# Node stage of a gated graph layer: batch norm applied by GpSimd to groups of rows before the transposes

## The chip, the cores and the metric

One core of a Trainium2 chip runs the whole program in one launch. The metric is the time of the kernel on the device, in microseconds; each time is the median of several runs.

## What is computed

The input is `x`, 50000 rows of 256 floats, and 25000 edges with two weights each. The reference, cut to what matters:

```python
h0 = maximum(layernorm(x), 0)                      # per row
h  = (h0 - mean(h0, axis=0)) * rsqrt(var(h0, axis=0) + eps) * gamma + beta
a_in  = segment_sum((h @ W_in  + b_in )[src] * w_in [:, None], dst)
a_out = segment_sum((h @ W_out + b_out)[dst] * w_out[:, None], src)
xi = concatenate((a_in, a_out), 1) @ W_x2i + b_x2i   # 50000 x 512
hh = h @ W_h2h                                       # 50000 x 512
i_i, i_n = split(xi, 2, 1); h_i, h_n = split(hh, 2, 1)
gate, new = sigmoid(i_i + h_i), tanh(i_n + h_n)
out = x + new + gate * (h - new)
```

## The kernel before

The kernel has three stages. The first one loads all rows once, takes the layer norm of each and the batch statistics of the 256 columns, while DMAs write zeros over the array `pre_gates` in DRAM (50000 rows of 512 floats and some more). The edge stage gathers rows for 196 tiles of 128 edges, projects them and adds the sums into `pre_gates` with indirect DMAs. The node stage, which the change is about, takes 98 groups of 512 rows (128 partitions, 4 rows in each; the last group is 112 partitions with 3 rows) in pairs of two rows per partition, 196 pairs in all. For each pair ScalarE makes `h0` from `x`, TensorE transposes it and multiplies it by `W_h2h`, which is scaled by the batch norm's factor ahead of the stage, with a further product of two constant rows for the batch norm's offset and `b_x2i`. VectorE adds the row of `pre_gates`, ScalarE takes the tanh of the sum (the sigmoid is a tanh of half its argument), and VectorE mixes `h` and `new` in three operations. GpSimd applies the batch norm to `h0` in place, once the transposes have read it, in two operations, and adds `x` to the mixed rows in a third. The order in each engine is fixed: VectorE does step a of the mix of pair k-2, the addition of pair k-1, step b of k-2, the low half of the transposed rows of k+1, and step c of k-2.

Of the kernel before, what the change touches and what calls it, by code (L numbers as in the profile page):

```python
# [33 lines left out]
P = 128  # L34
# [19 lines left out]
def build(nc, x, src, dst, w_in_edge, w_out_edge, gamma, beta, W_in, b_in, W_out, b_out, W_x2i, b_x2i, W_h2h, out):  # L54
# [39 lines left out]
    with ctx:  # L94
# [10 lines left out]
        pick2 = sb("pick2", [P, P], F32R)  # L105
# [13 lines left out]
        bx_row = sb("bx_row", [1, H2])  # L119
# [7 lines left out]
        const4 = sb("const4", [P, 3, H2], F32R)  # L127
# [7 lines left out]
        A_rows = sb("A_rows", [P, 2, D])  # L135
        C_rows = sb("C_rows", [P, 2, D])
# [9 lines left out]
        vec4 = [spare[k][0:4, :] for k in range(3)]  # L146
# [34 lines left out]

        pres = sb("pres", [P, SLOTS, ROWS, H2])

        pres_flat = pres[:, :, :, :].rearrange("p b r f -> p (b r f)")
        zeros = pres_flat[:, 0:CLEAR * H2]
# [6 lines left out]
        results = [g[:, 2 * k:2 * k + 2].rearrange("p b d f -> p (b d) f") for k in range(2)]  # L192
# [11 lines left out]
        vec_ps, rows_ps = (bank[4], bank[6], bank[7]), bank[5]  # L204
# [18 lines left out]
        zeros_set = sem("zeros_set")  # L223
# [22 lines left out]
        x3_in = [sem(f"x3_in_{b}") for b in range(SLOTS)]  # L246
        pre_in = [sem(f"pre_in_{b}") for b in range(SLOTS)]
        out_stored = [sem(f"out_stored_{b}") for b in range(2)]
# [21 lines left out]
        def over_groups3(engine, step):  # L270

            for b in range(SLOTS):
                step(b, 0, b)
            with engine.Fori(1, BODIES - 1) as i:
                for b in range(SLOTS):
                    step(i * SLOTS + b, i, b)
            for group in range((BODIES - 1) * SLOTS, GROUPS):
                step(group, group // SLOTS, group % SLOTS)

# [20 lines left out]
        UNIT = SLOTS * GATE_SETS  # L300
# [3 lines left out]
        def over_pairs(engine, step):  # L304

            for pos in range(2 * UNIT):
                step(Pair(0, pos))
            with engine.Fori(1, UNITS) as i:
                for pos in range(2 * UNIT):
                    step(Pair(i, pos))  # L310
            for pos in range(2 * (GROUPS - UNITS * UNIT)):
                step(Pair(UNITS, pos))

        class Pair:


            def __init__(self, unit, pos):
                groups, self.q = divmod(pos, 2)
                self.unit, self.pos = unit, pos
                self.group, self.index = unit * UNIT + groups, unit * (2 * UNIT) + pos  # L320
                self.turn, self.slot = unit * GATE_SETS + groups // SLOTS, groups % SLOTS
# [21 lines left out]
        def _(sp):  # L343
# [23 lines left out]
            def load3(what, group, b):  # L367
                n_p, n_r = size(group)
                rows, full, rest, loaded = (xs, x_full, x_rest, x3_in) if what == "x" else (pres, pre_full, pre_rest, pre_in)
                if n_p == P:  # L370
                    sp.dma_start(flat(rows[:, b]), full[:, bass.ds(group, 1), :].rearrange("p a f -> p (a f)")).then_inc(loaded[b], 16)
                else:
                    sp.dma_start(flat(rows[0:n_p, b, 0:n_r]), rest).then_inc(loaded[b], 16)

            def store3(group, turn, b):
                n_p, n_r = size(group)
                result = results[b % 2]
                if n_p == P:
                    sp.dma_start(out_full[:, bass.ds(group, 1), :].rearrange("p a f -> p (a f)"), flat(result)).then_inc(out_stored[b % 2], 16)
                else:  # L380
                    sp.dma_start(out_rest, flat(result[0:n_p, 0:n_r])).then_inc(out_stored[b % 2], 16)

            def nodes3(group, turn, b):
                sp.wait_ge(summed, group * 2 + 2)
                following = not isinstance(group, int) or group + SLOTS < GROUPS
                if following:
                    load3("x", group + SLOTS, b)
                store3(group, turn, b)
                if following:
                    load3("pre", group + SLOTS, b)  # L390
            for group in range(SLOTS):
                load3("x", group, group)
            for d in range(2):
                sp.wait_ge(scattered[d], 16 * TILES)
            for group in range(SLOTS):
                load3("pre", group, group)
            over_groups3(sp, nodes3)
            for b in range(2):
                sp.wait_ge(out_stored[b], 16 * len(range(b, GROUPS, 2)))
# [3 lines left out]
        def _(pool):  # L403
            nc.gpsimd.memset(zeros, 0.0).then_inc(zeros_set, 1)

            pool.wait_ge(zeros_set, 1)
            for k in range(CLEARS_AHEAD):
                pool.dma_start(pre_by_p[:, k * CLEAR * H2:(k + 1) * CLEAR * H2], zeros).then_inc(pre_cleared[k], 16)
# [8 lines left out]
            nc.gpsimd.memset(ones[:], 1.0).then_inc(pool_const, 1)  # L417

# [9 lines left out]
            pool.dma_start(bx_row[:], b_x2i.rearrange("(o n) -> o n", o=1)).then_inc(weights_in, 16)  # L428


            with pool.Fori(1, CLEARS // CLEARS_AHEAD) as i:
                for k in range(CLEARS_AHEAD):
                    pool.wait_ge(pre_cleared[k], i * 16)
                    pool.dma_start(pre_by_p[:, bass.ds((i * CLEARS_AHEAD + k) * (CLEAR * H2), CLEAR * H2)],  # L434
                                   zeros).then_inc(pre_cleared[k], 16)
            for k, (r, n) in enumerate(REST_CLEARS):
                pool.dma_start(pre_by_p[:, r * H2:(r + n) * H2], zeros[:, 0:n * H2]).then_inc(rest_cleared, 16)
# [35 lines left out]
            def scale_rows(p):  # L473
                pool.wait_ge(h3T_ready, p.index + 1)
                h = hs[0:p.parts, p.slot, p.j0:p.j1, :]
                nc.gpsimd.tensor_tensor(h, h, A_rows[0:p.parts, 0:p.rows, :], ALU.mult).then_inc(bn_scaled, 1)  # L476

            def shift_rows(p):
                pool.wait_ge(bn_scaled, p.index + 1)
                h = hs[0:p.parts, p.slot, p.j0:p.j1, :]  # L480
                nc.gpsimd.tensor_tensor(h, h, C_rows[0:p.parts, 0:p.rows, :], ALU.add).then_inc(bn_h_ready, 1)  # L481

            def finish(p):
                pool.wait_ge(mixed, p.index + 1)
# [20 lines left out]
        def _(act):  # L505
# [3 lines left out]
            def relu_rows(group, b, j0, j1):  # L509
                n_p, _ = size(group)  # L510
                for j in range(j0, j1):
                    ins = nc.scalar.activation(hs[0:n_p, b, j, :], xs[0:n_p, b, j, :], ACT.Relu,  # L512
# [11 lines left out]
            def relu1(group, b):  # L524
                act.wait_ge(ln_ready, group + 1)
                before(act, hT_ready, group, SLOTS)
                relu_rows(group, b, 0, size(group)[1]).then_inc(h_ready, 1)
# [19 lines left out]
            def save_constants():  # L547
                for k in range(3):
                    save_constant(k)
                act.wait_ge(rows_T, 1)  # L550
                for j in range(2):
# [70 lines left out]
            def relu3(p):  # L622
                act.wait_ge(x3_in[p.slot], p.turn * 16 + 16)
                before(act, summed, p.index, 2 * SLOTS)
                relu_rows(p.group, p.slot, p.j0, p.j1).then_inc(h3_ready, 1)
# [11 lines left out]
            def pair(p):  # L637
                if p.shifted(1).there:
                    save_hi3(p.shifted(1))
                if p.shifted(2).there:  # L640
                    relu3(p.shifted(2))
                if p.shifted(-1).there:
                    tanh(p.shifted(-1))
            for k in range(2):
# [7 lines left out]
        def _(dve):  # L652
# [14 lines left out]
            link(v.memset(pick2[:].bitcast(F32), 0.0))  # L667
            v.memset(pick2[0:2, :].bitcast(F32), 1.0)
# [83 lines left out]
            dve.wait_ge(weights_in, 14 * 16)  # L752
# [143 lines left out]
            link(constant(OUT))  # L896
            constant(2).then_inc(spare_used, 1)
# [20 lines left out]
            def operands(p):  # L918
                gates = gates_ps[p.gates][0:p.parts, 0:p.rows, :]
                return hs[0:p.parts, p.slot, p.j0:p.j1, :], gates[:, :, 0:D], gates[:, :, D:H2]  # L920
# [12 lines left out]
            def mix_c(p):  # L933
                h, _, new = operands(p)
# [214 lines left out]
```

## Time and profile before

| what | value |
|---|---|
| measured time, median of 3 runs | 2457.25 us (2452.89 to 2457.93) |
| the profiled execution: its time, its span | 2449.6 us, 2448.0 us |
| TensorE matmul, busy | 2183.4 us (89%) |
| VectorE, busy | 2167.8 us (89%) |
| GpSimd, busy | 1804.4 us (74%) |
| ScalarE, busy | 1551.6 us (63%) |
| from 1720 to 2420 us (700 us): TensorE, VectorE, ScalarE, GpSimd busy | 698.8, 667.6, 477.7, 700.0 us |
| in the same stretch: share of the DMA engines, rate | 78%, 278 GB/s |
| from 0 to 500 us: share of the DMA engines, rate | 88%, 331 GB/s |

The last scatter of the edge stage lands at 1704.6 us, so the node stage has the last 743 us of the span. Consecutive operations of one engine overlap in the records by some tenths of a microsecond or less, so that the pace of an engine is read from start to start and not from the length of one record. PE is TensorE, DVE is VectorE, ACT is ScalarE, POOL is GpSimd. L487 is line 487 of the kernel.

### The profile page before, as it was taken

The numbers are of one execution on the slowest core, as the hardware profiler recorded it, in microseconds if no ns is written. First come the engines' busy times: TensorE is split into PE (matmuls) and PEld (weight loads), VectorE is DVE, ScalarE is ACT, GpSimd is POOL, SyncE is SP. The second block draws the span as 40 slices with busy tenths as digits, with TensorE's granted clock in tenths as the row PEclk, the third lists the DMA queues.
The fourth block names the chain that finished last, engine by engine and source line by source line (L and its number), as shares of the span: only waits on it lengthen the run. The fifth ranks groups of instructions, "written<-read, shape, count | busy, mean of one in ns | idle before, by whom it ended". The sixth has DMA issues, their size and how long they took to land.

```text
span 2448.0 us, 43529 instructions
## 1 busy us (share of the span) xinstructions
PE 2183.4 (89%) x10237; PEld 1676.0 (68%) x10237; DVE 2167.8 (89%) x7509; ACT 1551.6 (63%) x3058; POOL 1804.4 (74%) x1496
## 2 busy tenths in 40 slices
PE   3555554899999999999999999997999999999998
PEld 2444443577777777777777777775888888888886
DVE  3888887899999999999999999994999999999998
ACT  1666664566666666666666666665666666666665
POOL 3111112488888888888888888886999999999999
PEclk8555555999999999999999999999999999999999
DMA  8999996477777777777777778777777777777776
GB/s 330 398 398 400 403 399 251 101 125 124 123 124 124 124 123 124 124 124 123 123 125 124 123 123 125 123 124 137 247 284 278 275 278 279 283 282 280 276 275 228
DMA packets 147618, 516.21 MB, mean 211 GB/s; under 512 B 20844, under 2 KB 21624, under 8 KB 122616
## 3 DMA queue, kind: packets, MB, share of 16 engines
q0 software_dynamic: 90336, 259.32, 50.8%
q1 hardware_dynamic: 57240, 256.43, 29.2%
q8 instruction: 14, 0.23, 0.0%
q14 instruction: 28, 0.23, 0.0%
HBM read 258.68 MB, written 256.98 MB: 211 GB/s over the span
## 4 chain that ended last, share of the span: by engine, by line
DMA 36%; POOL 30%; issue 14%; DVE 13%; ACT 4%; PE 2%; SPq 1%; POOLq 0%; DVEq 0%; ACTq 0%
DMA pre_gates<-pres,rows_u 27%; POOL hs L481 10%; POOL hs L476 10%; DMA xs<-in_x 8%; POOL pres L444 6%; POOL pre_gates L458 2%; ACT hs L512 2%; DVE ln_stats L724 2%; POOL g L487 2%; DVE e_stats L805 1%; DVE out_lo L792 1%; DVE in_lo L787 1%; DVE junk L831 1%; ACT gT_hi L596 1%; DVE gT_lo L783 1%
## 5 line engine op out<-in xcount | busy, mean ns | idle before, releaser
L458 POOL DMA_INDIRECT pre_gates<-pres,rows_u x392 | 620.4, 1583 | 141.1 <-issue 115.9
L444 POOL DMA_INDIRECT pres<-in_x,gather_cols x392 | 385.4, 983 | 161.0 <-DMA pre_gates<-pres,rows_u 97.8
L512 ACT ACTIVATE hs<-xs,ln_b,ln_r 128x256 f32<-128x256 f32 (+1 forms) x782 | 416.1, 592 | 73.5 <-DMA xs<-in_x 73.5
L994 PE MATMUL psum<-ident,hs 128*128 128x128 f32 (+1 forms) x782 | 191.4, 426 | 179.8 <-ACT hs L512 179.7
L1026 PE MATMUL psum<-M_hi,gT_hi 128*128 128x512 f32 x784 | 326.8, 417 | 0.0
L1026 PE MATMUL psum<-Wh_hi,gT_hi 128*128 128x512 f32 (+1 forms) x782 | 311.3, 398 | 0.0
L1028 PE MATMUL psum<-M_hi,gT_lo 128*128 128x512 f32 x784 | 310.6, 396 | 0.0
L1027 PE MATMUL psum<-M_lo,gT_hi 128*128 128x512 f32 x784 | 309.6, 395 | 0.0
L1027 PE MATMUL psum<-Wh_lo,gT_hi 128*128 128x512 f32 (+1 forms) x782 | 309.6, 396 | 0.0
L1028 PE MATMUL psum<-Wh_hi,gT_lo 128*128 128x512 f32 (+1 forms) x782 | 308.2, 394 | 0.0
L994 PEld LDWEIGHTS psum<-ident,hs 128*128 128x128 f32 (+1 forms) x782 | 153.1, 223 | 218.5 <-issue 153.5
L434 POOL DMA_DIRECT2D pre_gates<-pres x94 | 50.0, 532 | 327.2 <-DMA pre_gates<-pres 327.2
L564 ACT COPY pres<-psum 128x512 f32<-128x512 f32 x196 | 115.0, 586 | 256.0 <-DVE in_lo L787 252.0
L476 POOL TENSOR_TENSOR hs<-hs,A_rows 128x512 f32<-128x512 f32 x196 | 266.5, 1360 | 6.4 <-PE psum L1107 6.4
L481 POOL TENSOR_TENSOR hs<-hs,C_rows 128x512 f32<-128x512 f32 x196 | 265.8, 1356 | 0.3
L487 POOL TENSOR_TENSOR g<-hs,xs 128x512 f32<-128x512 f32 x196 | 264.7, 1351 | 0.8 <-DVE hs L936 0.8
L1037 PEld LDWEIGHTS psum<-merge,g 128*128 128x128 f32 x1568 | 236.5, 191 | 37.2 <-issue 1.3
L915 DVE TENSOR_TENSOR psum<-psum,pres 128x1024 f32<-128x1024 f32 x196 | 239.7, 1223 | 18.3 <-DMA pres<-pre_gates 15.6
L1037 PE MATMUL psum<-merge,g 128*128 128x128 f32 x1568 | 239.4, 275 | 0.0
L584 ACT ACTIVATE g<-pres,e_b,e_r 128x256 f32<-128x256 f32 x392 | 237.0, 606 | 0.9 <-DVE e_b L822 0.9
L630 ACT CAST gT_hi<-psum 128x512 fp32r<-128x512 f32 x196 | 114.7, 585 | 154.5 <-PE psum L1107 153.1
L635 ACT ACTIVATE psum<-psum 128x1024 f32<-128x1024 f32 x196 | 196.6, 1003 | 20.7 <-DVE psum L915 18.9
(148 smaller groups left out, 5331.5 us busy)
## 6 DMA issues: line engine op xcount, KB each, us to landing
pre_gates<-pres POOLq DMA_DIRECT2D x98, 1024.0 KB, 7.5
xs<-in_x SPq DMA_DIRECT2D x194, 512.0 KB, 5.3
pres<-pre_gates SPq DMA_DIRECT2D x97, 1024.0 KB, 6.9
out<-g SPq DMA_DIRECT2D x97, 512.0 KB, 4.8
pres<-in_x,gather_cols POOLq DMA_INDIRECT x392, 3.7
pre_gates<-pres,rows_u POOLq DMA_INDIRECT x392, 4.9
Wx<-in_L_gnn_W_x2i POOLq DMA_DIRECT2D x2, 512.0 KB, 8.4
xs<-in_x SPq DMA_DIRECT2D x2, 336.0 KB, 6.6
```

Of the source, the lines that this page charges most:

```text
L444: nc.gpsimd.indirect_dma_start(out=xg[d][t % SLOTS], out_offset=None, in_=x, in_offset=bass.IndirectOffsetOnAxis(ap=gather_cols[:, t, d:d ...
L458: nc.gpsimd.indirect_dma_start(out=pre, out_offset=bass.IndirectOffsetOnAxis(ap=rows_u[:, t % SLOTS, d:d + 1], axis=0), in_=pre_new[d][t % ...
L476: nc.gpsimd.tensor_tensor(h, h, A_rows[0:p.parts, 0:p.rows, :], ALU.mult).then_inc(bn_scaled, 1)
L481: nc.gpsimd.tensor_tensor(h, h, C_rows[0:p.parts, 0:p.rows, :], ALU.add).then_inc(bn_h_ready, 1)
L487: nc.gpsimd.tensor_tensor(results[p.slot % 2][0:p.parts, p.j0:p.j1, :], hs[0:p.parts, p.slot, p.j0:p.j1, :], xs[0:p.parts, p.slot, p.j0:p. ...
L512: ins = nc.scalar.activation(hs[0:n_p, b, j, :], xs[0:n_p, b, j, :], ACT.Relu, bias=ln_b[0:n_p, bass.ds(group, 1), j], scale=ln_r[0:n_p, b ...
L915: v.tensor_tensor(gates, gates, pres[0:p.parts, p.slot, p.j0:p.j1, :], ALU.add).then_inc(gates_in, 1)
L994: ins = transpose(hT_ps1[b][c][:, j * n_p:(j + 1) * n_p], hs[0:n_p, b, j, c * P:(c + 1) * P], ident[0:n_p, 0:n_p])
L1026: mm(to, left_hi, right_hi, start=first, stop=False)
L1027: mm(to, left_hi, right_lo, start=False, stop=False)
L1028: return mm(to, left_lo, right_hi, start=False, stop=last)
L1037: ins = mm(gT_ps[b % 2][:, d, c, :], g[:, b, d, c * P:(c + 1) * P], merge[:, b, d, :], start=True, stop=True)
```

## The change

In the node stage GpSimd applies the batch norm to a whole group (up to four rows of each partition in one operation) before TensorE transposes it, and adds `x` to whole groups too. `W_h2h` is then used without the batch norm's factor, with the gate's half alone halved. The offset of the batch norm is in `h` itself, and `b_x2i` is written into `pre_gates` by the DMAs that wrote zeros, so the product with the constant rows is gone from every row. Buffers are added in memory that the earlier stages leave free: eight for `x` instead of four, six for `h`, four for results instead of two; ScalarE makes `h0` six pairs ahead instead of two. The rows of `pre_gates` of a group are loaded as soon as the fourth group ahead of it has been added. The mix writes to the result's buffer and no longer in place. In the diff `blank` is the old `zeros`, and the loop of the node stage over groups runs two groups beyond the last for the stores.

```diff
-        results = [g[:, 2 * k:2 * k + 2].rearrange("p b d f -> p (b d) f") for k in range(2)]
+        def groups_in(tile):
+            dims = " ".join("abcd"[:len(tile.shape) - 1])
+            flat_tile = tile[:].rearrange(f"p {dims} -> p ({dims})")
+            return [flat_tile[:, k:k + ROWS * D].rearrange("p (r f) -> p r f", r=ROWS) for k in range(0, flat_tile.shape[1], ROWS * D)]
+
+        results = groups_in(g) + groups_in(merge) + [more_results[:]]
+        x3 = groups_in(xs) + groups_in(Wx) + groups_in(Wh) + groups_in(edge_rows)
+        h3 = groups_in(hs) + groups_in(M)
...
+            def load3(what, g3):
+                if what == "x":
+                    rows, full, rest, loaded = x3[g3.x_slot], x_full, x_rest, x3_in[g3.x_slot]
                 else:
-                    sp.dma_start(flat(rows[0:n_p, b, 0:n_r]), rest).then_inc(loaded[b], 16)
-
-            def store3(group, turn, b):
-                n_p, n_r = size(group)
-                result = results[b % 2]
-                if n_p == P:
-                    sp.dma_start(out_full[:, bass.ds(group, 1), :].rearrange("p a f -> p (a f)"), flat(result)).then_inc(out_stored[b % 2], 16)
+                    rows, full, rest, loaded = pres[:, g3.slot], pre_full, pre_rest, pre_in[g3.slot]
...
+            def nodes3(g3):
+
+                if g3.shifted(4).there and g3.there:
+                    sp.wait_ge(gates_in, g3.index * 2 + 2)
+                    load3("pre", g3.shifted(4))
+                if g3.shifted(-2).there:
+                    sp.wait_ge(summed, g3.index - 1)
+                    store3(g3.shifted(-2))
+                    if g3.shifted(6).there:
+                        load3("x", g3.shifted(6))
...
-            nc.gpsimd.memset(zeros, 0.0).then_inc(zeros_set, 1)
-
-            pool.wait_ge(zeros_set, 1)
-            for k in range(CLEARS_AHEAD):
-                pool.dma_start(pre_by_p[:, k * CLEAR * H2:(k + 1) * CLEAR * H2], zeros).then_inc(pre_cleared[k], 16)
+            pool.dma_start(blank_rows, b_x2i.rearrange("(q r n) -> q r n", q=1, r=1).to_broadcast([P, CLEAR, H2])).then_inc(bias_in, 16)
...
+            pool.wait_ge(blank_set, 1)
+            for k in range(CLEARS_AHEAD):
+                pool.dma_start(pre_by_p[:, k * CLEAR * H2:(k + 1) * CLEAR * H2], blank).then_inc(pre_cleared[k], 16)
...
-            def scale_rows(p):
-                pool.wait_ge(h3T_ready, p.index + 1)
-                h = hs[0:p.parts, p.slot, p.j0:p.j1, :]
-                nc.gpsimd.tensor_tensor(h, h, A_rows[0:p.parts, 0:p.rows, :], ALU.mult).then_inc(bn_scaled, 1)
-
-            def shift_rows(p):
-                pool.wait_ge(bn_scaled, p.index + 1)
-                h = hs[0:p.parts, p.slot, p.j0:p.j1, :]
-                nc.gpsimd.tensor_tensor(h, h, C_rows[0:p.parts, 0:p.rows, :], ALU.add).then_inc(bn_h_ready, 1)
-
-            def finish(p):
-                pool.wait_ge(mixed, p.index + 1)
-                if p.q == 0:
-                    before(pool, out_stored[p.slot % 2], p.turn * 2 + p.slot // 2, 1, 16)
-                nc.gpsimd.tensor_tensor(results[p.slot % 2][0:p.parts, p.j0:p.j1, :], hs[0:p.parts, p.slot, p.j0:p.j1, :],
-                                        xs[0:p.parts, p.slot, p.j0:p.j1, :], ALU.add).then_inc(summed, 1)
-
-            def pair(p):
-                if p.shifted(1).there:
-                    scale_rows(p.shifted(1))
-                if p.shifted(-3).there:
-                    finish(p.shifted(-3))
-                if p.shifted(1).there:
-                    shift_rows(p.shifted(1))
-            scale_rows(FIRST)
-            shift_rows(FIRST)
-            over_pairs(pool, pair)
-            for k in (-2, -1, 0):
-                finish(LAST.shifted(k))
+            def rows3(g3, buffers, slot):
+                return buffers[slot][0:g3.parts, 0:g3.rows, :]
+
+            def scale_rows(g3):
+                pool.wait_ge(h3_ready, g3.index * 2 + 2)
+                h = rows3(g3, h3, g3.h_slot)
+                nc.gpsimd.tensor_tensor(h, h, A_rows[0:g3.parts, 0:g3.rows, :], ALU.mult).then_inc(bn_scaled, 1)
+
+            def shift_rows(g3):
+                pool.wait_ge(bn_scaled, g3.index + 1)
+                h = rows3(g3, h3, g3.h_slot)
+                nc.gpsimd.tensor_tensor(h, h, C_rows[0:g3.parts, 0:g3.rows, :], ALU.add).then_inc(bn_h_ready, 1)
+
+            def finish(g3):
+                pool.wait_ge(mixed, g3.index * 2 + 2)
+                result = rows3(g3, results, g3.slot)
+                nc.gpsimd.tensor_tensor(result, result, rows3(g3, x3, g3.x_slot), ALU.add).then_inc(summed, 1)
+
+            def nodes3(g3):
+                if g3.shifted(1).there:
+                    shift_rows(g3.shifted(1))
+                if g3.shifted(-2).there:
+                    finish(g3.shifted(-2))
+                if g3.shifted(2).there:
+                    scale_rows(g3.shifted(2))
+            scale_rows(Group(0, 0))
+            shift_rows(Group(0, 0))
+            scale_rows(Group(0, 1))
+            over_groups3(pool, nodes3, 2)
...
+                act.wait_ge(x3_in[p.x_slot], p.x_turn * 16 + 16)
+                before(act, diff_ready, p.index, 2 * len(h3))
+                relu_rows(p.group, h3[p.h_slot], x3[p.x_slot], p.j0, p.j1).then_inc(h3_ready, 1)
...
+                if p.shifted(6).there:
+                    relu3(p.shifted(6))
...
+            dve.wait_ge(bias_in, 16)
+            v.tensor_scalar(blank_rows[:, :, 0:D], blank_rows[:, :, 0:D], 0.5, None, ALU.mult).then_inc(blank_set, 1)
...
+                if k % 3 == 2:
+                    v.tensor_scalar(scaled[k][:, 0:D], raw[:, 0:D], 0.5, None, ALU.mult)
+                    v.tensor_copy(scaled[k][:, D:H2], raw[:, D:H2]).then_inc(scaled_ready, 1)
+                    continue
...
+                return results[p.slot][0:p.parts, p.j0:p.j1, :], gates[:, :, 0:D], gates[:, :, D:H2]
 
             def mix_a(p):
-                h, _, new = operands(p)
+                mix, _, new = operands(p)
                 dve.wait_ge(gates_ready, p.index + 1)
-                dve.wait_ge(bn_h_ready, p.index + 1)
-                v.tensor_tensor(h, h, new, ALU.subtract).then_inc(diff_ready, 1)
+                if p.q == 0:
+                    before(dve, out_stored[p.slot], p.turn, 1, 16)
+                v.tensor_tensor(mix, h3[p.h_slot][0:p.parts, p.j0:p.j1, :], new, ALU.subtract).then_inc(diff_ready, 1)
 
             def mix_b(p):
-                h, gate, _ = operands(p)
+                mix, gate, _ = operands(p)
                 dve.wait_ge(diff_ready, p.index + 1)
-                v.scalar_tensor_tensor(h, gate, 1.0, h, ALU.add, ALU.mult).then_inc(gated_ready, 1)
+                v.scalar_tensor_tensor(mix, gate, 1.0, mix, ALU.add, ALU.mult).then_inc(gated_ready, 1)
 
             def mix_c(p):
-                h, _, new = operands(p)
+                mix, _, new = operands(p)
                 dve.wait_ge(gated_ready, p.index + 1)
-                v.scalar_tensor_tensor(h, h, 0.5, new, ALU.mult, ALU.add).then_inc(mixed, 1)
+                v.scalar_tensor_tensor(mix, mix, 0.5, new, ALU.mult, ALU.add).then_inc(mixed, 1)
...
-                pe.wait_ge(h3_ready, p.index + 1)
+                pe.wait_ge(bn_h_ready, p.group + 1)
...
-                        ins = transpose(hT_ps3[p.half][:, j - p.j0, c, 0:p.parts], hs[0:p.parts, p.slot, j, c * P:(c + 1) * P],
+                        ins = transpose(hT_ps3[p.half][:, j - p.j0, c, 0:p.parts], h3[p.h_slot][0:p.parts, j, c * P:(c + 1) * P],
...
-                    mm(to, pick2[:, 0:p.parts], const4[:, 2, :], start=True, stop=False)
                     for c in range(KC):
                         ins = exact3(to, hT_hi[:, p.buf, j - p.j0, c, 0:p.parts], hT_lo[:, p.buf, j - p.j0, c, 0:p.parts],
-                                     Wh_hi[:, c, :], Wh_lo[:, c, :], False, c == KC - 1)
+                                     Wh_hi[:, c, :], Wh_lo[:, c, :], c == 0, c == KC - 1)
```

## Rows read from the trace of the kernel before

**Rows 1.** Timeline of GpSimd from 2425 us: start, length, engine, line, operation, tiles, shapes.

```profile
2428.74 1.35 POOL L487 TENSOR_TENSOR g<-hs,xs 128x512 f32<-128x512 f32 x1
2429.99 1.36 POOL L481 TENSOR_TENSOR hs<-hs,C_rows 128x512 f32<-128x512 f32 x1
...
2434.99 0.81 POOL L476 TENSOR_TENSOR hs<-hs,A_rows 112x256 f32<-112x256 f32 x1
2435.69 1.37 POOL L487 TENSOR_TENSOR g<-hs,xs 128x512 f32<-128x512 f32 x1
```

**Rows 2.** Chain of waits from 2425 us: start, length, what it was.

```profile
2425.62 1.15 DVE psum L915
...
2432.60 1.15 DVE psum L915
```

**Rows 3.** Timeline of TensorE from 2107 us, columns as in rows 1.

```profile
2107.76 0.39 PE L1116 MATMUL psum<-const,pick 128*128 128x512 f32 x1
2107.99 0.39 PE L1026 MATMUL psum<-Wh_hi,gT_hi 128*128 128x512 f32 x1
```

More of the change, by code:

```diff
@@ L104, in build @@
         ones = sb("ones", [P, P])
-        pick2 = sb("pick2", [P, P], F32R)
         dummy_rows = sb("dummy_rows", [P, 2])
@@ L118, in build @@
         bmsg = sb("bmsg", [P, 2, KC])
-        bx_row = sb("bx_row", [1, H2])
         gb = sb("gb", [P, 2, KC])
@@ L126, in build @@
         col4 = sb("col4", [P, 3, KC, 4])
-        const4 = sb("const4", [P, 3, H2], F32R)
+        const4 = sb("const4", [P, 2, H2], F32R)
         bn_mv = sb("bn_mv", [P, KC, 2])
@@ L134, in build @@
         rep = sb("rep", [P, 2, KC, P])
-        A_rows = sb("A_rows", [P, 2, D])
-        C_rows = sb("C_rows", [P, 2, D])
+        A_rows = sb("A_rows", [P, ROWS, D])
+        C_rows = sb("C_rows", [P, ROWS, D])
         xs = sb("xs", [P, SLOTS, ROWS, D])
@@ L145, in build @@
         scaled, spare4 = spare[0:6], spare[6][0:4, :]
-        vec4 = [spare[k][0:4, :] for k in range(3)]
+        vec4 = [spare[k][0:4, :] for k in range(2)]
         ln_stats = sb("ln_stats", [P, SLOTS, ROWS, 6])
@@ L180, in build @@
         s4 = sb("s4", [P, SLOTS, 2, P], F32R)
+        more_results = sb("more_results", [P, ROWS, D])
         pres = sb("pres", [P, SLOTS, ROWS, H2])
         pres_flat = pres[:, :, :, :].rearrange("p b r f -> p (b r f)")
-        zeros = pres_flat[:, 0:CLEAR * H2]
+        blank = pres_flat[:, 0:CLEAR * H2]
+        blank_rows = blank.rearrange("p (r f) -> p r f", r=CLEAR)
         NEW = pres_flat.shape[1] - 2 * SLOTS * H2
@@ L190, in build @@
         pre_new = [[pres_flat[:, NEW + (d * SLOTS + b) * H2:NEW + (d * SLOTS + b + 1) * H2] for b in range(SLOTS)] for d in range(2)]
-        results = [g[:, 2 * k:2 * k + 2].rearrange("p b d f -> p (b d) f") for k in range(2)]
+        def groups_in(tile):
[5 more added lines that the diff above has]
+        h3 = groups_in(hs) + groups_in(M)
+        assert len(results) == SLOTS and len(x3) == 2 * SLOTS and len(h3) == 6
         hT_hi, hT_lo = gT_hi, gT_lo
@@ L202, in build @@
         hT_ps1 = [[bank[2 * s + c] for c in range(KC)] for s in range(SLOTS)]
-        vec_ps, rows_ps = (bank[4], bank[6], bank[7]), bank[5]
+        vec_ps, rows_ps = (bank[4], bank[6]), bank[5]
         idx_ps = bank[0][:, 0:2 * P].rearrange("p (d r) -> p d r", d=2)
@@ L222, in build @@
         x_in = [sem(f"x_in_{b}") for b in range(SLOTS)]
-        zeros_set = sem("zeros_set")
+        blank_set, bias_in = sem("blank_set"), sem("bias_in")
         rest_cleared = sem("rest_cleared")
@@ L244, in build @@
         scattered = [sem(f"scattered_{d}") for d in ("in", "out")]
-        x3_in = [sem(f"x3_in_{b}") for b in range(SLOTS)]
+        x3_in = [sem(f"x3_in_{b}") for b in range(2 * SLOTS)]
         pre_in = [sem(f"pre_in_{b}") for b in range(SLOTS)]
-        out_stored = [sem(f"out_stored_{b}") for b in range(2)]
+        out_stored = [sem(f"out_stored_{b}") for b in range(SLOTS)]
         h3_ready, h3T_ready, h3T_hi, h3T_lo, own_ready, gates_in, gates_ready = sems(
@@ L268, in over_groups @@
                 step(group, BODIES, group % SLOTS)
[L270 to L278, printed above, removed]
         AHEAD = 4
@@ L298, in is_tile @@
             return not isinstance(t, int) or 0 <= t < TILES
-        UNIT = SLOTS * GATE_SETS
+        UNIT = 2 * SLOTS * GATE_SETS
         UNITS = FULL // UNIT
@@ L307, in over_pairs, with over_groups3, __init__, shifted @@
                 step(Pair(0, pos))
-            with engine.Fori(1, UNITS) as i:
+            with engine.Fori(1, UNITS - 1) as i:
                 for pos in range(2 * UNIT):
                     step(Pair(i, pos))
+            for pos in range(2 * UNIT):
+                step(Pair(UNITS - 1, pos))
             for pos in range(2 * (GROUPS - UNITS * UNIT)):
                 step(Pair(UNITS, pos))
+        def over_groups3(engine, step, more=0):
+            for pos in range(UNIT):
+                step(Group(0, pos))
+            with engine.Fori(1, UNITS - 1) as i:
+                for pos in range(UNIT):
+                    step(Group(i, pos))
+            for pos in range(UNIT):
+                step(Group(UNITS - 1, pos))
+            for pos in range(GROUPS - UNITS * UNIT + more):
+                step(Group(UNITS, pos))
+        class Group:
+            def __init__(self, unit, pos):
+                self.unit, self.pos = unit, pos
+                self.index = unit * UNIT + pos
+                self.turn, self.slot = unit * (UNIT // SLOTS) + pos // SLOTS, pos % SLOTS
+                self.x_turn, self.x_slot = unit * (UNIT // len(x3)) + pos // len(x3), pos % len(x3)
+                self.h_slot = pos % len(h3)
+                self.parts, self.rows = size(self.index)
+                self.there = not isinstance(unit, int) or 0 <= self.index < GROUPS
+            def shifted(self, k):
+                return Group(self.unit, self.pos + k)
         class Pair:
@@ L320, in __init__ @@
                 self.group, self.index = unit * UNIT + groups, unit * (2 * UNIT) + pos
-                self.turn, self.slot = unit * GATE_SETS + groups // SLOTS, groups % SLOTS
+                of = Group(unit, groups)
+                self.turn, self.slot, self.x_turn, self.x_slot, self.h_slot = of.turn, of.slot, of.x_turn, of.x_slot, of.h_slot
                 self.parts, rows = size(self.group)
@@ L365, in _ @@
             sp.wait_ge(spare_used, 1)
-            def load3(what, group, b):
-                n_p, n_r = size(group)
-                rows, full, rest, loaded = (xs, x_full, x_rest, x3_in) if what == "x" else (pres, pre_full, pre_rest, pre_in)
-                if n_p == P:
-                    sp.dma_start(flat(rows[:, b]), full[:, bass.ds(group, 1), :].rearrange("p a f -> p (a f)")).then_inc(loaded[b], 16)
-                else:
-                    sp.dma_start(flat(rows[0:n_p, b, 0:n_r]), rest).then_inc(loaded[b], 16)
@@ L375, in store3 @@
-            def store3(group, turn, b):
-                n_p, n_r = size(group)
-                result = results[b % 2]
-                if n_p == P:
-                    sp.dma_start(out_full[:, bass.ds(group, 1), :].rearrange("p a f -> p (a f)"), flat(result)).then_inc(out_stored[b % 2], 16)
-                else:
[L381 to L390, printed above, removed]
@@ L391, in _ @@
-            for group in range(SLOTS):
-                load3("x", group, group)
+            def load3(what, g3):
+                if what == "x":
+                    rows, full, rest, loaded = x3[g3.x_slot], x_full, x_rest, x3_in[g3.x_slot]
+                else:
+                    rows, full, rest, loaded = pres[:, g3.slot], pre_full, pre_rest, pre_in[g3.slot]
+                if g3.parts == P:
+                    sp.dma_start(flat(rows), full[:, bass.ds(g3.index, 1), :].rearrange("p a f -> p (a f)")).then_inc(loaded, 16)
+                else:
+                    sp.dma_start(flat(rows[0:g3.parts, 0:g3.rows]), rest).then_inc(loaded, 16)
@@ new lines, in store3 @@
+            def store3(g3):
+                result = results[g3.slot]
+                if g3.parts == P:
+                    sp.dma_start(out_full[:, bass.ds(g3.index, 1), :].rearrange("p a f -> p (a f)"),
+                                 flat(result)).then_inc(out_stored[g3.slot], 16)
+                else:
+                    sp.dma_start(out_rest, flat(result[0:g3.parts, 0:g3.rows])).then_inc(out_stored[g3.slot], 16)
+            def nodes3(g3):
[7 more added lines that the diff above has]
+                        load3("x", g3.shifted(6))
@@ L393, in _ @@
+            for group in range(len(x3)):
+                load3("x", Group(0, group))
             for d in range(2):
@@ L395, in _ @@
             for group in range(SLOTS):
[L396 to L399, printed above, removed]
+                load3("pre", Group(0, group))
+            over_groups3(sp, nodes3, 2)
+            for b in range(SLOTS):
+                sp.wait_ge(out_stored[b], 16 * len(range(b, GROUPS, SLOTS)))
         @block.gpsimd
         def _(pool):
-            nc.gpsimd.memset(zeros, 0.0).then_inc(zeros_set, 1)
-            pool.wait_ge(zeros_set, 1)
-            for k in range(CLEARS_AHEAD):
-                pool.dma_start(pre_by_p[:, k * CLEAR * H2:(k + 1) * CLEAR * H2], zeros).then_inc(pre_cleared[k], 16)
+            pool.dma_start(blank_rows, b_x2i.rearrange("(q r n) -> q r n", q=1, r=1).to_broadcast([P, CLEAR, H2])).then_inc(bias_in, 16)
             nc.gpsimd.memset(ident[:], 0.0)
@@ L427, in _ @@
                     pool.dma_start(where[:, c:c + 1], a[c * P:(c + 1) * P].rearrange("(p o) -> p o", o=1)).then_inc(weights_in, 16)
-            pool.dma_start(bx_row[:], b_x2i.rearrange("(o n) -> o n", o=1)).then_inc(weights_in, 16)
             with pool.Fori(1, CLEARS // CLEARS_AHEAD) as i:
@@ L434, in _ @@
                     pool.dma_start(pre_by_p[:, bass.ds((i * CLEARS_AHEAD + k) * (CLEAR * H2), CLEAR * H2)],
-                                   zeros).then_inc(pre_cleared[k], 16)
+                                   blank).then_inc(pre_cleared[k], 16)
             for k, (r, n) in enumerate(REST_CLEARS):
-                pool.dma_start(pre_by_p[:, r * H2:(r + n) * H2], zeros[:, 0:n * H2]).then_inc(rest_cleared, 16)
+                pool.dma_start(pre_by_p[:, r * H2:(r + n) * H2], blank[:, 0:n * H2]).then_inc(rest_cleared, 16)
             GATHERS_AHEAD = SLOTS + 3
@@ L507, in _, with relu_rows @@
             act.wait_ge(M_ready, 2 * KC)
-            def relu_rows(group, b, j0, j1):
+            def relu_rows(group, to, rows, j0, j1):
                 n_p, _ = size(group)
                 for j in range(j0, j1):
-                    ins = nc.scalar.activation(hs[0:n_p, b, j, :], xs[0:n_p, b, j, :], ACT.Relu,
+                    ins = nc.scalar.activation(to[0:n_p, j, :], rows[0:n_p, j, :], ACT.Relu,
                                                bias=ln_b[0:n_p, bass.ds(group, 1), j], scale=ln_r[0:n_p, bass.ds(group, 1), j])
@@ L526, in relu1 @@
                 before(act, hT_ready, group, SLOTS)
-                relu_rows(group, b, 0, size(group)[1]).then_inc(h_ready, 1)
+                relu_rows(group, hs[:, b], xs[:, b], 0, size(group)[1]).then_inc(h_ready, 1)
             over_groups(act, nodes1)
@@ L547, in save_constants @@
             def save_constants():
-                for k in range(3):
+                for k in range(2):
                     save_constant(k)
                 act.wait_ge(rows_T, 1)
-                for j in range(2):
+                for j in range(ROWS):
                     nc.scalar.copy(A_rows[:, j, :], rows_ps[:, 0:D])
@@ L622, in relu3 @@
             def relu3(p):
-                act.wait_ge(x3_in[p.slot], p.turn * 16 + 16)
-                before(act, summed, p.index, 2 * SLOTS)
-                relu_rows(p.group, p.slot, p.j0, p.j1).then_inc(h3_ready, 1)
+                act.wait_ge(x3_in[p.x_slot], p.x_turn * 16 + 16)
+                before(act, diff_ready, p.index, 2 * len(h3))
+                relu_rows(p.group, h3[p.h_slot], x3[p.x_slot], p.j0, p.j1).then_inc(h3_ready, 1)
             def save_hi3(p):
@@ L639, in pair @@
                     save_hi3(p.shifted(1))
-                if p.shifted(2).there:
-                    relu3(p.shifted(2))
+                if p.shifted(6).there:
+                    relu3(p.shifted(6))
                 if p.shifted(-1).there:
                     tanh(p.shifted(-1))
-            for k in range(2):
+            for k in range(6):
                 relu3(FIRST.shifted(k))
@@ L666, in _ @@
             v.memset(s4[:].bitcast(F32), 0.0)
-            link(v.memset(pick2[:].bitcast(F32), 0.0))
-            v.memset(pick2[0:2, :].bitcast(F32), 1.0)
+            dve.wait_ge(bias_in, 16)
+            v.tensor_scalar(blank_rows[:, :, 0:D], blank_rows[:, :, 0:D], 0.5, None, ALU.mult).then_inc(blank_set, 1)
             dve.wait_ge(pool_const, 1)
@@ L751, in _ @@
             ins.then_inc(bn_var, 1)
-            dve.wait_ge(weights_in, 14 * 16)
+            dve.wait_ge(weights_in, 13 * 16)
             dve.wait_ge(bn_std_ready, 1)
@@ L895, in _ @@
             link(constant(IN))
-            link(constant(OUT))
-            constant(2).then_inc(spare_used, 1)
+            constant(OUT).then_inc(spare_used, 1)
             for t in range(1 - AHEAD, 0):
@@ L968, in _ @@
                 ins.then_inc(edgeT_ready, 1)
-            pe.wait_ge(weights_in, 14 * 16)
+            pe.wait_ge(weights_in, 13 * 16)
             for d in range(2):
@@ L1015, in _ @@
                 ins.then_inc(vec_ready, 1)
-            for c in range(KC):
-                mm(vec_ps[2][0:4, :], col4[:, 0, c, :], Wh[:, c, :], start=(c == 0), stop=False)
-            mm(vec_ps[2][0:4, :], ones[0:1, 0:4], bx_row[:], start=False, stop=True).then_inc(vec_ready, 1)
             for k in range(2):
```

1 line of the change is left out of this document (removed).

## Prediction

> In the node stage two engines run without a gap: TensorE is busy for 698.8 of 700 us and GpSimd for all of them, and VectorE follows with 667.6 us. GpSimd starts an operation on 512 floats per partition every 1.25 us [rows 1]; three of them make 3.75 us a pair, which is the pace of the whole stage, and the chain of waits runs through them there.
>
> The change takes work from both. TensorE loses two products with constant rows in each pair, which take 2107.99 - 2107.76 = 0.23 us each from start to start [rows 3], so it falls to about 3.3 us. GpSimd does as many elements in half as many operations. One on 256 floats holds it for 0.70 us, one on 512 for 1.25 us [rows 1], so 256 floats cost 0.55 us and 0.15 us is fixed. An operation on 1024 floats should start the next after 2.35 us, and three of them every two pairs give 3.53 us a pair. VectorE keeps all its operations; where it held the chain, two pairs took 2432.60 - 2425.62 = 6.98 us, 3.49 us each [rows 2]. GpSimd and VectorE are then nearly equal, and as neither hides the other's waits I take 3.60 us a pair: 0.15 us less over 196 pairs is 29 us.
>
> Given back: GpSimd's first two operations now stand before the first transpose, mostly while the last scatter and the first loads land, and the last addition covers a whole group; I give 2 us to both. The clears wait for the bias to arrive and to be halved, some 4 us in a stage with the DMA engines 88% busy, of which I count 2. The edge stage is untouched. So about 25 us come off.
>
> The strongest way to the other side: the transposes now wait for GpSimd, which hands over a whole group at once, so that TensorE and VectorE stall at each group and two engines of nearly one pace never fill the gaps; at 3.85 us a pair the kernel would take about 2480 us.
>
> I predict 2432 us, between 2417 and 2448 us, with chances of 0.90 for faster by over 0.2%, 0.05 for within 0.2% and 0.05 for slower.

## The result and the profile after

The changed kernel takes 2422.48 us (median of 4 runs, 2418.93 to 2425.02), the one before 2456.46 us (4 runs): a ratio of 0.9857 with a 95% interval of 0.984 to 0.9873, 34 us less. The two profiled executions differ by less, 2449.6 against 2425.0 us (spans 2448.0 and 2423.4 us), since the profiled one of before is shorter than each of its timed runs and that of after the longest of its four. The sums below are those of the two traces; the other 9 us are spread between runs. The kernel before, timed anew beside each set of experiments below, took 2454.1 to 2456.5 us, so that a difference of a microsecond or two between sets shows nothing.

The busy time by stretches in the changed kernel's trace, from the window view (columns: stretch, length, busy us of each engine with its instructions, granted clock of TensorE, share of the DMA engines, GB/s):

```profile
0.00:500.00 500.00, 266.41 (x1073) 200.48 (x1074) 384.05 (x1491) 267.83 (x586) 106.34 (x160) 0.60 0.90 336
500.00:1600.00 1100.00, 1095.55 (x5243) 818.86 (x5242) 1010.05 (x4720) 726.99 (x1573) 886.29 (x696) 1.00 0.81 124
1600.00:1720.00 120.00, 99.25 (x455) 74.22 (x454) 77.25 (x326) 69.92 (x142) 89.76 (x61) 0.90 0.76 132
1720.00:2400.00 680.00, 648.46 (x3023) 500.69 (x3024) 670.81 (x949) 478.94 (x752) 665.04 (x281) 0.99 0.86 287
```

In the node stage TensorE is no longer busy all the time (648.5 of 680 us), while VectorE, with 670.8 us, now has the largest busy time and GpSimd the next. The DMA engines are busier than before (86% against 78%) and still not full.

GpSimd in the timeline of the changed kernel, to be read against [rows 1]:

```profile
1899.52 2.40 POOL L511 TENSOR_TENSOR M<-M,A_rows 128x1024 f32<-128x1024 f32 x1
1902.01 2.40 POOL L516 TENSOR_TENSOR M<-M,C_rows 128x1024 f32<-128x1024 f32 x1
1904.35 2.41 POOL L521 TENSOR_TENSOR g<-g,xs 128x1024 f32<-128x1024 f32 x1
1906.71 2.41 POOL L511 TENSOR_TENSOR M<-M,A_rows 128x1024 f32<-128x1024 f32 x1
```

From one scaling (L511) to the next it is 1906.71 - 1899.52 = 7.19 us for a group, 3.59 us a pair. The last addition and the next scaling follow after 2.35 us, but the shift (L516) follows the scaling it depends on after 2.49 us.

VectorE where it leads, in the chain of waits of the changed kernel, against [rows 2]:

```profile
1742.65 1.14 DVE psum L950
...
1746.18 1.14 DVE psum L950
...
1749.70 1.14 DVE psum L950
```

Its own pace is 3.52 us a pair. The median step between two additions of the gates (L950) is 3.52 us and the mean is (2413.21 - 1712.96) / 195 = 3.59 us; before, it was (2438.88 - 1709.52) / 195 = 3.74 us. The product of [rows 3] has no line in the changed trace. What ended the idle time of TensorE (PE, and PEld for its weight loads) and of VectorE from 1800 to 2300 us (us in total, times, longest):

```profile
...
PEld psum L1059 <- issue: 19.8, 76, 0.6
PEld psum L1140 <- POOL hs L516: 17.2, 21, 0.9
PEld psum L1140 <- POOL M L516: 9.2, 12, 0.9
PE psum L1140 <- POOL hs L516: 8.0, 18, 0.5
PEld psum L1140 <- issue: 6.0, 1, 6.0
PE psum L1140 <- issue: 5.6, 1, 5.6
DVE more_results L962 <- issue: 4.7, 1, 4.7
```

Two things are new: short waits of the transposes (L1140) for GpSimd's shift, and one long stop of TensorE and of VectorE that no other engine ended.

### The profile page after: what moved, and what is told of

It reads as the page before. It is cut to its first block, busy times and chain, and to the rows that moved or that the text cites. A ratio compares the mean times of both kernels' runs of the same rounds, so it can differ in the third digit from the quotient of the medians.

```text
span 2423.4 us, 41404 instructions
## 1 busy us (share of the span) xinstructions
PE 2120.8 (88%) x9840; PEld 1602.3 (66%) x9840; DVE 2158.5 (89%) x7506; ACT 1549.8 (64%) x3059; POOL 1758.7 (73%) x1201
## 4 chain that ended last, share of the span: by engine, by line
DMA 35%; POOL 24%; DVE 22%; issue 11%; ACT 4%; PE 2%; SPq 1%; DVEq 0%; POOLq 0%; ACTq 0%
DMA pre_gates<-pres,rows_u 25%; DMA xs<-in_x 8%; POOL pres L476 6%; POOL hs L511 4%; POOL g L521 3%; DVE psum L950 3%; POOL hs L516 3%; ACT hs L544 2%; POOL M L511 2%; POOL pre_gates L490 2%; DVE ln_stats L756 2%; DVE e_stats L841 2%; POOL merge L521 2%; DVE out_lo L828 2%; POOL more_results L521 1%
## 5 line engine op out<-in xcount | busy, mean ns | idle before, releaser
L490 POOL DMA_INDIRECT pre_gates<-pres,rows_u x392 | 616.4, 1572 | 143.1 <-issue 119.8
L1059 PE MATMUL psum<-Wh_hi,gT_hi 128*128 128x512 f32 (+1 forms) x782 | 326.2, 417 | 7.4 <-DVE g L972 2.5
L544 ACT ACTIVATE hs<-xs,ln_b,ln_r 128x256 f32<-128x256 f32 x526 | 275.5, 589 | 3.2 <-DMA xs<-in_x 3.2
L950 DVE TENSOR_TENSOR psum<-psum,pres 128x1024 f32<-128x1024 f32 x196 | 239.8, 1223 | 5.5 <-PE psum L1061 5.5
L756 DVE BATCH_NORM_STATS2 ln_stats<-xs 128x6 f32<-128x256 f32 x391 | 137.0, 413 | 61.8 <-DMA xs<-in_x 61.7
L1059 PEld LDWEIGHTS psum<-Wh_hi,gT_hi 128*128 128x128 f32 (+1 forms) x782 | 147.9, 189 | 57.1 <-issue 26.1
L1059 PEld LDWEIGHTS psum<-M_hi,gT_hi 128*128 128x128 f32 x784 | 147.7, 188 | 35.8 <-ACT pres L596 5.4
```

The source lines that it names most:

```text
L490: nc.gpsimd.indirect_dma_start(out=pre, out_offset=bass.IndirectOffsetOnAxis(ap=rows_u[:, t % SLOTS, d:d + 1], axis=0), in_=pre_new[d][t % ...
L544: ins = nc.scalar.activation(to[0:n_p, j, :], rows[0:n_p, j, :], ACT.Relu, bias=ln_b[0:n_p, bass.ds(group, 1), j], scale=ln_r[0:n_p, bass. ...
L756: ins = v.bn_stats(ln_stats[0:n_p, b, j, :], xs[0:n_p, b, j, :])
L950: v.tensor_tensor(gates, gates, pres[0:p.parts, p.slot, p.j0:p.j1, :], ALU.add).then_inc(gates_in, 1)
L1059: mm(to, left_hi, right_hi, start=first, stop=False)
```

## Experiments

The first four experiments share their chip and the runs of the kernel before, 2455.3 us there (25 runs). The last two ran on two others, where it took 2454.69 us (7 runs) and 2454.06 us (9 runs).

**GpSimd's operations cut in two.** Only the sizes change; the order is that of the change, and `halves` gives rows 0 to 2 and 2 to the end.

```diff
-                nc.gpsimd.tensor_tensor(h, h, A_rows[0:g3.parts, 0:g3.rows, :], ALU.mult).then_inc(bn_scaled, 1)
+                for j0, j1 in halves(g3):
+                    ins = nc.gpsimd.tensor_tensor(h[:, j0:j1, :], h[:, j0:j1, :], A_rows[0:g3.parts, 0:j1 - j0, :], ALU.mult)
+                ins.then_inc(bn_scaled, 1)
...
```

> The changed kernel, with each of GpSimd's three operations on a group cut into two on 512 floats per partition; waits, buffers, order and TensorE's work stay as changed. Theory A (GpSimd set the pace of the node stage, and half as many operations made it faster): GpSimd is back at six starts of 1.25 us per group, 3.75 us a pair instead of 3.59, so the kernel takes some 30 us more than the changed one, 2447 to 2458 us. Rival B (the product that went from TensorE made it faster) and rival C (the deeper buffers did): the kernel stays at 2419 to 2428 us.

It took 2462.13 us (10 runs), a ratio of 1.0027 to before (1.0013 to 1.0042): more than the 2447 to 2458 us that were expected, and slower than the kernel before. Its timeline of GpSimd (x2: two operations):

```profile
1902.82 2.53 POOL L522 TENSOR_TENSOR hs<-hs,C_rows 128x512 f32<-128x512 f32 x2
1905.31 2.52 POOL L530 TENSOR_TENSOR more_results<-more_results,edge_rows 128x512 f32<-128x512 f32 x2
1907.80 2.55 POOL L515 TENSOR_TENSOR hs<-hs,A_rows 128x512 f32<-128x512 f32 x2
1910.42 2.54 POOL L522 TENSOR_TENSOR hs<-hs,C_rows 128x512 f32<-128x512 f32 x2
```

A group takes 1910.42 - 1902.82 = 7.60 us, 3.80 us a pair: six operations at 1.25 us, and 0.1 us more between the scaling and its shift. The other engines' work and the buffers are as changed, and the whole gain is gone. The 0.1 us were not in the expected 3.75 us a pair. That bears out theory A and shows that the deeper buffers and the missing product bring nothing by themselves at that pace.

**The kernel before without the product of constant rows.** It leaves out the batch norm's offset and the bias of the gates.

```diff
-                    mm(to, pick2[:, 0:p.parts], const4[:, 2, :], start=True, stop=False)
...
-                                     Wh_hi[:, c, :], Wh_lo[:, c, :], False, c == KC - 1)
+                                     Wh_hi[:, c, :], Wh_lo[:, c, :], c == 0, c == KC - 1)
```

> The kernel before, with only the products of constant rows left out of the node stage (the offset of the batch norm and the bias are then missing from the gates). Theory A: TensorE has 0.46 us a pair less to do but GpSimd still starts three operations every 3.75 us, so the time is that of the kernel before, 2450 to 2459 us. Rival B: the pace falls with TensorE's, towards VectorE's 3.5 us, and the kernel takes 2415 to 2435 us.

It took 2452.16 us (10 runs), ratio 0.9988 (0.9976 to 1.0). In its trace the mean step of the node stage is 727.2 / 195 = 3.73 us, GpSimd works in all 680 us from 1720 to 2400 us, and TensorE has gaps, by its waits from 1800 to 2300 us:

```profile
PEld psum L1026 <- DVE gT_lo L906: 33.1, 41, 1.0
PE psum L1026 <- DVE hs L936: 31.8, 62, 0.8
```

The cut on TensorE alone turned into waiting. Rival B falls.

**The changed kernel with a product put back.** Its constant is zero; it is there for its time.

```diff
                 for j in range(p.j0, p.j1):
                     to = gates_ps[p.gates][0:p.parts, j - p.j0, :]
+                    mm(to, s4[:, 0, 0, 0:p.parts], const4[:, 2, :], start=True, stop=False)
                     for c in range(KC):
```

> The changed kernel, with one product of 512 columns put back ahead of each row's own product (it adds zeros). TensorE then has the work of before, 3.69 us a pair by its starts in the trace of before. If TensorE was a second limit right under GpSimd's 3.75 us, the pace rises from 3.59 to 3.69 us or a little more and the kernel takes 20 to 27 us more than the changed one, 2440 to 2450 us: then the fewer operations of GpSimd could not have paid without this cut. If TensorE's full busy share before was only waiting drawn as work, and GpSimd alone mattered, it stays at 2419 to 2428 us.

It took 2453.64 us (10 runs), ratio 0.9994 (0.9979 to 1.001): the gain is gone here too, though GpSimd's operations are large. It is 31 us above the changed kernel where 20 to 27 were expected. TensorE's transposes of three pairs in its timeline:

```profile
1902.58 0.60 PE L1140 MATMUL psum<-ident,hs 128*128 128x128 f32 x4
...
1906.30 0.60 PE L1140 MATMUL psum<-ident,hs 128*128 128x128 f32 x4
...
1910.01 0.60 PE L1140 MATMUL psum<-ident,hs 128*128 128x128 f32 x4
```

3.71 us a pair, and the engine that waits is now GpSimd, for VectorE's mix (17.9 us from 1800 to 2300 us, where it waited 3.1 us in the changed kernel). TensorE was a second limit, 0.04 us a pair under the first.

**GpSimd's scaling ahead of the last addition.**

```diff
                 if g3.shifted(1).there:
                     shift_rows(g3.shifted(1))
-                if g3.shifted(-2).there:
-                    finish(g3.shifted(-2))
                 if g3.shifted(2).there:
                     scale_rows(g3.shifted(2))
+                if g3.shifted(-2).there:
+                    finish(g3.shifted(-2))
```

> The changed kernel, with GpSimd's scaling of group g+2 ahead of the last addition of group g-2, so that no shift stands directly behind the scaling that it needs. In the changed kernel a shift starts 2.49 us after that scaling, where the other operations follow after 2.35 us. If GpSimd still sets the pace (3.59 us a pair), the pace falls by 0.07 us to VectorE's 3.52 us, and the kernel takes 8 to 14 us less than the changed one, 2408 to 2416 us. If VectorE or TensorE sets it, the time stays at 2419 to 2427 us.

It took 2422.32 us (4 runs), the changed kernel's time, so the 8 to 14 us did not come. Yet its trace shows the effect in each group. GpSimd's shift now comes 2.37 us after the operation ahead of it:

```profile
1898.85 2.39 POOL L511 TENSOR_TENSOR M<-M,A_rows 128x1024 f32<-128x1024 f32 x1
1901.21 2.40 POOL L521 TENSOR_TENSOR g<-g,xs 128x1024 f32<-128x1024 f32 x1
1903.58 2.39 POOL L516 TENSOR_TENSOR M<-M,C_rows 128x1024 f32<-128x1024 f32 x1
1905.94 2.38 POOL L511 TENSOR_TENSOR hs<-hs,A_rows 128x1024 f32<-128x1024 f32 x1
```

A group takes 7.09 us, 3.55 us a pair, and at 1900 and at 2200 us the chain of waits runs through VectorE. The mean step is 695.4 / 195 = 3.57 us against 3.59, so at most 5 us were to be had, which the times of 4 runs on either side, 4.5 to 6 us apart among themselves, do not resolve. Both traces have the long stop near 2050 us; what it hides is the question of the last two runs.

**The node stage written out.** The loops of the stage, over pairs and over groups, in all engines:

```diff
-            with engine.Fori(1, UNITS - 1) as i:
+            for i in range(1, UNITS - 1):
```

> The changed kernel, with the node stage of all engines written out in full: the loop of two passes over 24 groups (48 pairs) is gone, so nothing jumps back. In the changed kernel's trace TensorE and VectorE stop once, where that loop jumps back, for some 5 us with no waited-for engine, and the two pairs there take 14.0 us instead of 7.1. If the jump back over a body that long is the cause, the gap is gone, no new one comes, and the kernel takes 3 to 8 us less than the changed one, 2414 to 2420 us. If the stop has to do with the place in the data or with the amount of code as such, it stays or comes at other places, and the time is 2420 to 2426 us or more.

It took 2418.66 us (4 runs), ratio 0.985 (0.9834 to 0.9866), 3.8 us under the changed kernel. That difference alone is near the spread of the runs, and by the ratios to before, 0.985 against 0.9857, it would be under 2 us; the traces are clear. The timeline of VectorE in the changed kernel, where the loop jumps back (the 95th and 96th pairs):

```profile
2050.76 0.68 DVE L972 SCALAR_TENSOR_TENSOR merge<-merge,psum 128x512 f32<-128x512 f32 x1
2056.11 0.69 DVE L962 TENSOR_TENSOR more_results<-M,psum 128x512 f32<-128x512 f32 x1 [4.68 <-issue]
2056.72 1.23 DVE L950 TENSOR_TENSOR psum<-psum,pres 128x1024 f32<-128x1024 f32 x1
2057.85 0.68 DVE L967 SCALAR_TENSOR_TENSOR more_results<-psum,more_results 128x512 f32<-128x512 f32 x1
2059.14 0.69 DVE L941 TENSOR_TENSOR gT_lo<-psum,gT_hi 128x512 fp32r<-128x512 f32 x1 [0.60 <-ACT gT_hi L662]
```

and of the written-out kernel at the same place:

```profile
2050.81 0.67 DVE L972 SCALAR_TENSOR_TENSOR more_results<-more_results,psum 128x512 f32<-128x512 f32 x1
2051.40 0.68 DVE L962 TENSOR_TENSOR more_results<-M,psum 128x512 f32<-128x512 f32 x1
2052.00 1.22 DVE L950 TENSOR_TENSOR psum<-psum,pres 128x1024 f32<-128x1024 f32 x1
```

The stop is gone and none came elsewhere. The DMA view has queues of kind instruction, which tell whether code was loaded (columns: transfers, MB, share). From 1890 to 2430 us the kernel before has one queue, and none for instructions, though its loop jumps back every 90 us (24 pairs of 3.75 us):

```profile
q1 hardware_dynamic: 31076, 150.49, 78.3%
```

The changed kernel, in the same stretch:

```profile
q8 instruction: 22, 0.36, 0.2%
q14 instruction: 24, 0.20, 0.1%
```

and in the 7 us from 2051 to 2058 us alone, in and behind the stop:

```profile
q8 instruction: 2, 0.03, 1.7%
q14 instruction: 4, 0.03, 1.4%
```

The written-out kernel loads code too, 36 transfers from 1890 to 2430 us, but none from 2051 to 2058 us, and nothing stops for them. But the stage got only 2.6 us shorter in the trace (697.6 against 700.2 us), as from the 73rd pair on its pace is 3.58 to 3.60 us, GpSimd's, where the changed kernel ran at 3.53 to 3.58 us after the stop.

**Both edits.**

> The changed kernel with both earlier edits: GpSimd scales group g+2 ahead of the last addition of group g-2, and the node stage is written out in full. Alone, the new order changed nothing in the measured time and the written-out stage took 3.8 us off. If GpSimd's pace of 3.59 us a pair is the limit of the changed kernel, and the stop at the jump back only hid it (GpSimd works on while TensorE and VectorE stand, and VectorE then catches up at 3.53 us), the two together give 3.53 us a pair from end to end: 8 to 12 us less than the written-out stage alone, 2406 to 2411 us. If the order is worth nothing in itself, the time is that of the written-out stage, 2416 to 2420 us.

It took 2411.83 us (5 runs), ratio 0.982 (0.9807 to 0.9834): 6.8 us under the written-out stage alone, just short of what was expected (on another chip; each against its own runs of before, it is 42 us against 36). In the traces the node stage goes from 697.6 to 688.8 us, 8.8 us less, 3.53 us a pair from end to end. VectorE's additions in its timeline:

```profile
2052.76 1.22 DVE L950 TENSOR_TENSOR psum<-psum,pres 128x1024 f32<-128x1024 f32 x1
...
2056.28 1.22 DVE L950 TENSOR_TENSOR psum<-psum,pres 128x1024 f32<-128x1024 f32 x1
...
2059.80 1.22 DVE L950 TENSOR_TENSOR psum<-psum,pres 128x1024 f32<-128x1024 f32 x1
```

So GpSimd's pace of 3.59 us is a limit of the changed kernel, and the stop hid part of it.

## Why the prediction was right, and where its steps were not

The prediction was 2432 us (2417 to 2448); the measured time is 2422.48 us, against 2456.46 us before. Its direction and its main cause hold, some of its terms do not, and that its sum agrees with the traces is in part luck.

**The main cause.** In the node stage of the kernel before, GpSimd set the pace: three operations on 512 floats per partition, 1.25 us each, 3.75 us a pair of rows per partition. The change halves their number and keeps their elements; one on 1024 floats takes 2.35 us, so that about 0.15 us of fixed time is saved with each pair of operations made one. With the change as it is but these operations cut in two again, the kernel took 2462.13 us, at 3.80 us a pair. The Trainium skill, GPSIMD Engine Reference, section 3.1 (Elementwise, side-by-side cycle accounting), tells of a dispatch per instruction on top of a cost per element and gives 4497 ns for an addition of 2048 floats; the traces agree, as 0.70, 1.25 and 2.35 us for 256, 512 and 1024 floats lie on a line that would give about 4.55 us for 2048, an estimate.

**The second half of the cause.** In the prediction it was said that both TensorE and GpSimd are full and that the change takes work from both. Both cuts were needed. The kernel before without the product of constant rows took 2452.16 us, a ratio of 0.9988: TensorE only waited more. The changed kernel with such a product put back took 2453.64 us, a ratio of 0.9994 to before: TensorE then needs 3.71 us a pair and holds everything; the 0.04 us a pair that are left of the gain, some 8 us, went to the losses told below. So alone the one cut gave 0.1% and the other nothing, and together they gave 34 us. Ahead of that run 20 to 27 us were expected for the product, and it cost 31: the expectation put 3.69 us against 3.59, while the traces have 3.74 against 3.59 us on the mean, since a kernel that TensorE holds at 3.71 us makes nothing up after a stop. Whether the deeper buffers were needed as well was not tried: no run had the larger operations with the old buffers, and what is shown is that the buffers without the larger operations bring nothing.

**The pace afterwards, its size right by luck.** 3.60 us a pair was forecast, 3.59 us is the mean step. The way there was another. GpSimd was taken at 3.53 us a pair, by its operations alone. But in the new order the shift of a group stands directly behind the scaling it depends on and starts 2.49 us after it instead of 2.35 us: 7.19 us a group, 3.59 us a pair. The 0.07 us that were added for waits between GpSimd and VectorE stand in fact for a dependence inside GpSimd (0.06 us a pair), and that their size came out is luck. VectorE's pace was taken at 3.49 us from the end of the kernel before; where it leads in the changed kernel it is 3.52 us. And a stop was not foreseen at all: the loop of the node stage is twice as long as before, 48 pairs instead of 24, and where it jumps back VectorE stands for 4.68 us and TensorE for 5.56 us, with no engine to wait for; two pairs take 14.0 us there instead of 7.1, 1.3 us more than TensorE's stop alone, as the next products run at the lower clock (granted clock 0.50 from 2057 to 2061 us, 0.43 us apart instead of 0.23). With the stage written out in full there is no stop and the kernel took 2418.66 us. The Trainium skill, Runtime: NRT & Kernel Launch, section "Instruction fetch mechanics", says that a taken branch to a page of code that is not loaded forces its fetch by DMA before execution goes on; by that rule the trace agrees, with the one stop at the one jump back and its end with the jump. The DMA transfers of instructions bear it out: six of them fall into 2051 to 2058 us, against 46 in the 540 us from 1890 to 2430 us. The loop of 24 pairs before shows no such stop and not one such transfer in those 540 us, which fits code that stays loaded; with 48 pairs the second pass is loaded too (12 transfers from 2070 to 2220 us). The written-out stage has 36 such transfers in those 540 us and no stop. So it is the jump to code that must be loaded, and not the loading as such, that stops the engines; which transfer each of them waited for is not shown. GpSimd, whose loop jumps back too, has no gap there until it waits 3.1 us for VectorE.

**Why the stop cost less than it is long.** GpSimd loses only 5.53 - 2.36 = 3.2 us in it, as it works ahead meanwhile, and with that lead VectorE runs at its own 3.52 us for a while. So the two losses hide each other in part. In the traces the 195 steps of the stage take 700.2 us; with GpSimd's scaling put ahead of its last addition, so that no shift stands directly behind its scaling, 695.4 us; with the stage written out 697.6 us; with both 688.8 us: 4.8 and 2.6 us alone, 11.4 together. The measured times say the same with more spread: 2422.32, 2418.66 and, with both, 2411.83 us against 2422.48, which is 10.7 us off, at 3.53 us a pair.

**The terms around the stage.** For the start and the end of the stage together 2 us were given, which was too small. From the issue of the last scatter to the first addition of the gates it is 1712.96 - 1698.37 = 14.6 us, before it was 1709.52 - 1699.74 = 9.8 us: 4.8 us more. GpSimd's two operations on the first group start only behind the last scatter, the transposes at 1704.88 us, and the first products then run at half the clock (granted clock 0.50 from 1705 to 1712 us), 0.43 us apart instead of 0.23. Before, TensorE had done the first pair's products during the last scatters, and the stage began when the first rows of `pre_gates` arrived. The end of the stage is 1.1 us longer. The clears start at 12.26 instead of 3.07 us; the first scatter is issued at 463.06 instead of 460.09 us, 3 us later where 2 were forecast for clears that wait for the bias, but other executions of changed kernels lie between 459.9 and 469.6 us, so that this term is not sure. That the edge stage stays as it was, was wrong by 4.3 us, to the good: the 391 steps from its first to its last scatter take 1235.3 us instead of 1239.7 us.

**The sum of the two traces.** Start +3.0, edge stage -4.3, start of the node stage +4.8, its 195 steps 700.2 - 729.4 = -29.2, its end +1.1: -24.6 us, as the spans show. The forecast was -29 + 2 + 2 = -25. The two agree since the ends and the start, 4.9 us worse than forecast, were met by the 4.3 us of the edge stage, which nobody counted on. The other 9 us of the measured 34 are no mechanism that was found; they come from which executions were profiled.

**The strongest way to the other side**, said the prediction, was 3.85 us a pair, by stalls at each handover of a group. The waits of the transposes for GpSimd are there, at most 0.9 us each, and TensorE has the slack for them since the product is gone: it is busy for 648.5 of 680 us, where it was busy for 678.8.

## What to carry to other kernels

Where two engines are both full to within a few hundredths of a microsecond a step, a cut on either alone measures as nothing, and only both together show what each was worth: before dropping an idea that "did nothing", find out which engine stood right behind it. Count the starts of an in-order engine and not only its busy time, and put an independent operation between two that depend on each other. When buffers of several periods make a loop body longer, look at the jump back for a stop that no engine ended, and at the DMA queues for transfers of instructions while the loop runs.

## What the runs showed that was not expected

- A loop body of 48 pairs costs a stop of 4.7 us on VectorE and 5.6 us on TensorE at its jump back; one of 24 pairs shows none. The DMA queues differ in the same way: from 1890 to 2430 us the short loop loads no code at all, the long one 46 times.
- The scatters of the edge stage follow each other faster in all executions of changed kernels (1234.6 to 1235.7 us for 391 steps) than with the old code (1239.65 and 1241.04 us), evenly over the stage, 0.01 us each, though neither the scatters nor the gathers were edited. The scatters themselves are 1572 instead of 1583 ns long. What does it was not tried and stays open.
- TensorE fell back to the lower clock (1.2 GHz: granted clock 0.50, products 0.43 us apart) after it had stood for 18.8 us for the first normalised group, and its first twelve products took 1712.65 - 1707.37 = 5.3 us. It does so after the stop of 5.56 us too, and in the kernel before after 9.02 us of waiting (granted clock 0.50 from 1711.4 to 1717 us).
